# Routed experts computed on rows sorted by expert through DRAM, in 15 units of 512 rows

**Profiler page.** One profiled execution on the slowest core, in us unless ns is written; L12 is line 12 of the kernel. 1 busy time (PEld: TensorE's weight loads), 2 busy tenths in 40 slices (PEclk: granted clock), 3 DMA queues, 4 the chain that ended last, 5 costly groups with the idle time before them and its releaser, 6 DMA issues.

```text
span 1552.5 us, 22898 instructions
## 1 busy us (share of the span) xinstructions
PE 1479.8 (95%) x6972; PEld 1046.8 (67%) x6972; DVE 1235.1 (80%) x2221; ACT 1169.3 (75%) x2302; POOL 276.3 (18%) x233
## 2 busy tenths in 40 slices
PE   8999997899999999999999999999999996999998
PEld 6788885566656666666666666665665664788886
DVE  7977777687987888789689698798788876877776
ACT  5888884288678687787777867868777783888886
POOL 4400001432031030220212203203113021500000
PEclk8999998799999999999999999999999996999999
DMA  3411110110110101101101102011010110311111
GB/s 91 133 40 41 41 34 12 33 37 9 38 43 8 39 23 31 38 14 40 36 14 40 33 14 45 9 38 43 8 39 12 37 42 24 97 34 48 34 34 47
DMA packets 47941, 57.17 MB, mean 37 GB/s; under 512 B 14864, under 2 KB 30914, under 8 KB 45762
## 3 DMA queue, kind: packets, MB, share of 16 engines
q1 hardware_dynamic: 47840, 55.95, 13.8%
HBM read 37.32 MB, written 1.31 MB: 25 GB/s over the span
## 4 chain that ended last, share of the span: by engine, by line
PE 76%; DVE 8%; ACT 6%; issue 5%; DMA 4%; SPq 1%; POOL 0%; DVEq 0%; ACTq 0%; POOLq 0%
PE bank L1195 7%; PE bank L1122 6%; PE bank L1172 6%; PE bank L1197 6%; PE bank L1196 6%; PE bank L1173 6%; PE bank L1032 5%; PE bank L979 5%; PE bank L980 5%; PE bank L1034 5%; PE bank L1033 5%; PE bank L981 5%; PE bank L1094 4%; DVE w_hi L905 2%; DMA sums<-raw 2%
## 5 line engine op out<-in xcount | busy, mean ns | idle before, releaser
L652 ACT ACTIVATE hbuf<-bank 128x512 f32<-128x512 f32 (+3 forms) x640 | 342.6, 535 | 221.9 <-PE bank L1173 107.7
L905 DVE TENSOR_TENSOR w_hi<-hbuf,w_hi 128x512 fp32r<-128x512 f32 (+3 forms) x640 | 428.3, 669 | 99.8 <-ACT w_hi L654 58.8
L841 DVE TENSOR_REDUCE max_part<-bank 128x1 f32<-128x512 f32 (+3 forms) x640 | 378.5, 602 | 65.4 <-PE bank L1125 37.3
L654 ACT ACTIVATE w_hi<-bank 128x512 fp32r<-128x512 f32 (+3 forms) x640 | 340.2, 532 | 0.0
L574 ACT ACTIVATE hbuf<-bank,b1T 128x512 f32<-128x512 f32 x320 | 225.0, 703 | 57.8 <-PE bank L981 47.5
L799 DVE TENSOR_TENSOR q_rows_B<-hbuf,q_cross_B 128x512 fp32r<-128x512 f32 x160 | 115.1, 727 | 52.3 <-ACT q_cross_B L576 51.8
L799 DVE TENSOR_TENSOR k_rows_B<-hbuf,k_cross_B 128x512 fp32r<-128x512 f32 x160 | 114.6, 726 | 44.3 <-ACT k_cross_B L576 44.2
L1195 PE MATMUL bank<-w_hi,w_lo 128*65 128x512 f32 (+1 forms) x320 | 128.8, 403 | 13.5 <-DVE w_hi L905 11.8
L1122 PE MATMUL bank<-w_lo,w_hi 65*128 65x512 f32 (+2 forms) x320 | 138.9, 448 | 1.1 <-DVE max_part L841 0.5
L1172 PE MATMUL bank<-w_hi,w_lo 67*128 67x512 f32 (+1 forms) x320 | 127.5, 398 | 10.1 <-ACT w_hi L654 5.9
L1195 PE MATMUL bank<-w_hi,v_B 128*65 128x512 f32 (+1 forms) x320 | 124.2, 388 | 7.0 <-DVE w_hi L905 6.7
(11 more groups left out here) (155 smaller groups left out, 2856.7 us busy)
## 6 DMA issues: line engine op xcount, KB each, us to landing
qk_stage<-w_rows SPq DMA_DIRECT2D x64, 256.0 KB, 3.2
qk_stage<-in_L_ffn_W SPq DMA_DIRECT2D x28, 256.0 KB, 3.0
xnT_lo<-w_lo SPq DMA_DIRECT2D x8, 512.0 KB, 4.8
xnT_hi<-w_hi SPq DMA_DIRECT2D x8, 512.0 KB, 6.4
w_lo<-inv_row SPq DMA_DIRECT2D x32, 128.0 KB, 2.8
k_cross_B<-k_rows_B SPq DMA_DIRECT2D x8, 512.0 KB, 4.4
q_cross_B<-q_rows_B SPq DMA_DIRECT2D x8, 512.0 KB, 6.5
gate<-inv_row SPq DMA_DIRECT2D x32, 128.0 KB, 2.8
```

What stands on the lines that cost most here:

```text
L652: act.activation(prob[:, n % 2, 0:width], bank[n % 2][:, 0:width], ACT.Exp, scale=SCALE)
L654: act.activation(prob_hi[:, n % 4, 0:width], bank[n % 2][:, 0:width], ACT.Exp, scale=SCALE)\
L841: dve.reduce_max(max_part[:, i, part:part + 1], bank[ring[c % len(ring)]][:, 0:width], axis=AX.X)\
L905: dve.tensor_tensor(prob_lo[:, n % 2, 0:width], prob[:, n % 2, 0:width], prob_hi[:, n % 4, 0:width].bitcast(F32), ALU.subtract).then_inc(p ...
```

**Timings so far.**

- time, median of 3 runs: 1556.23 us (1555.43 to 1556.52)
- the profiled execution: 1554.25 us, span 1552.5 us
- mean granted TensorE clock: 0.973 of full speed
- busy share: PE 95%, DVE 80%, ACT 75%, POOL 18%
- chain that ended last: PE 76%, DVE 8%, ACT 6%, issue 5%, DMA 4%
- DMA: 57.17 MB, 47,941 packets

**Computes.**

```python
x = x + 0.5 * ffn(layernorm(x))
x = x + attention(layernorm(x))
x = x + 0.5 * ffn(layernorm(x))

def ffn(x):                      # 2 shared experts, 8 routed ones, top 2 of 8, hidden size 512
    sh = gelu(einsum('td,sdh->sth', xf, sW1) + sb1[:, None, :])
    shared = (einsum('sth,shd->std', sh, sW2) + sb2[:, None, :]).mean(axis=0)
    topk_vals, topk_idx = top_k(xf @ rW + rb, 2)
    w = sum(softmax(topk_vals)[:, :, None] * onehot(topk_idx), axis=1)      # zero for 6 of 8 experts
    h = gelu(einsum('td,edh->eth', xf, W1) + b1[:, None, :])
    y = einsum('eth,ehd->etd', h, W2) + b2[:, None, :]
    return shared + einsum('te,etd->td', w, y)
```

**Change tried.** Each token's row is put twice, once for each chosen expert, into a DRAM buffer `x_sorted` in which every expert's rows begin at a multiple of 512 (15 units of 512 rows always suffice). The place of a row comes from counts made by two matmuls and a scan on VectorE. The routed units load their 512 rows, their expert's split weights (1 MB, saved to DRAM in the first layer) and its biases; each output is transposed and scattered to `y_parts` by the token id that travels with the row, and at the end both parts of each token are loaded back, scaled and added. The shared experts run first (8 units). For the second expert layer no weights are split again. The diff, cut to its core; `NU` is 23, `SHARED` 8, `ROUTED` 15, `ROW` 129, `EARLY` 3:

```diff
+    ROUTED = (TOP * T - E) // BANK + E
+    RETURN_AT = {4: [0], 6: [1], 8: [2], 10: [3]}
+        def split_after(u):
+            if u < 2:
+                return [S + u]
+            if u == 4:
+                return [S + 2]
+            return [u - SHARED + S + EARLY] if SHARED <= u < SHARED + E - EARLY else []
...
         sync:
+            def load_raw(e):
+                if e >= 2:
+                    sp.wait_ge(w1_lo_ready, e - 2 + 1)
+                    sp.wait_ge(w2_lo_ready, e - 2 + 1)
...
+            def save_split(e):
+                sp.wait_ge(w1_lo_ready, e + 1)
+                sp.wait_ge(w2_lo_ready, e + 1)
+                sp.dma_start(w_split[e], split_at(e).bitcast(F32)).then_inc(w_saved[e], 16)
+            def load_unit(f, i):
+                u = SHARED + i
+                slot = slot_of(u)
+                if f == 0:
+                    sp.wait_ge(w_saved[S + min(i, E - 1)], 16)
+                before = last_unit_in(slot, u)
+                if before is not None:
+                    sp.wait_ge(y_added, f * NU + before + 1 + CR_YA)
+                e = sp.value_load(expert_u[0:1, i:i + 1], min_val=0, max_val=E - 1)
+                sp.dma_start(slots[slot].bitcast(F32), w_split[bass.ds(e + S, 1)].rearrange("o p c -> (o p) c"))\
+                sp.dma_start(bias_cols[:, slot, :], b_cols[bass.ds(e, 1)].rearrange("o p c -> (o p) c"))\
...
+                sp.dma_start(xs[i % XS], x_sorted[i * BANK:(i + 1) * BANK, :].rearrange("(a p) c -> p a c", p=P))\
+            def load_units(f):
+                sp.wait_ge(placed, f + 1)
+                sp.wait_ge(x_scattered, 16 * TOP * TILES * (f + 1))
...
+                for i in range(ROUTED):
+                    load_unit(f, i)
+                    e = S + EARLY + i
+                    if f == 0 and e < ALL:
+                        save_split(e)
+                        if e + 2 < ALL:
+                            load_raw(e + 2)
+            for e in range(2):
+                load_raw(e)
+            sp.wait_ge(consts_ready, 1)
+            sp.dma_start(x_sorted.rearrange("(a p) c -> p a c", p=P),
+                         filling[:].rearrange("p (o c) -> p o c", o=1).broadcast_to([P, ROUTED * GQ, ROW]))\
+            for e in range(S + EARLY):
+                save_split(e)
+                load_raw(e + 2)
...
+            load_units(0)
+            load_back(0)
...
         gpsimd:
+            def scatter_x(f):
...
+                for k in range(TOP):
+                    for a in range(TILES):
+                        pool.indirect_dma_start(x_sorted, bass.IndirectOffsetOnAxis(place_u[:, k, a:a + 1], 0),
+                                                x_rows[:, a, k, :], None).then_inc(x_scattered, 16)
+            def scatter_y(f, i):
+                pool.wait_ge(y_tok_copied, f * ROUTED + i + 1)
+                for a in range(GQ):
+                    pool.indirect_dma_start(y_parts, bass.IndirectOffsetOnAxis(row_u[:, i, a:a + 1], 0),
+                                            y_tok[i % 2][:, a, :], None, bounds_check=TOP * T - 1, oob_is_err=False)\
...
             rstd(0)
+            for e in range(S + EARLY):
+                lo_w1(e)
+                lo_w2(e)
+                if e == 0:
                     second_choice(0)
+            scatter_x(0)
+            for e in range(S + EARLY, ALL):
+                lo_w1(e)
+                lo_w2(e)
+            for i in range(ROUTED):
+                scatter_y(0, i)
             row_surroundings_A()
+            pool.wait_ge(xs_mm, ROUTED)
+            pool.dma_start(x_sorted[:, P:ROW].rearrange("(a p) c -> p a c", p=P),
+                           filling[:, P:ROW].rearrange("p (o c) -> p o c", o=1).broadcast_to([P, ROUTED * GQ, 1]),
             rstd(1)
...
-            pool.wait_ge(pv_mm, 2 * NS * (PAIRS - 1) + NS + CR_PV)
-            for e in range(T // HID):
-                split_w1(e)
             rstd(2)
-            pool.wait_ge(pv_mm, 2 * NS * PAIRS + CR_PV)
-            for e in range(T // HID, ALL):
-                split_w1(e)
...
+            second_choice(1)
+            scatter_x(1)
+            for i in range(ROUTED):
+                scatter_y(1, i)
...
         vector:
+            def add_routed(f, g):
...
+                dve.wait_ge(y_back_loaded[g], 32 * (f + 1))
+                for k in range(TOP):
+                    for t in range(g * GQ, g * GQ + GQ):
+                        ins = dve.scalar_tensor_tensor(
+                            out=resid[:, t, :], in0=y_back[:, TOP * g + k, (t - g * GQ) * P:(t - g * GQ + 1) * P],
+                            scalar=share[:, k, t:t + 1], in1=resid[:, t, :], op0=ALU.mult, op1=ALU.add)
...
         tensor:
+                for u in range(NU + 2):
+                    if u < NU:
+                        first_layer(u)
+                    if u == ROUTE_AT:
+                        route()
+                    if SHARED <= u + 1 < NU:
+                        turn_rows(u + 1 - SHARED)
+                    for g in RETURN_AT.get(u, []):
+                        return_shared(g)
+                    if 1 <= u < NU + 1:
+                        second_layer(u - 1)
+                    if SHARED <= u - 2 < NU:
+                        turn_output(u - 2 - SHARED)
```

More of the change, by code:

```diff
@@ L82, in macaron_kernel, with slot_of, last_unit_in @@
     PROJ = PIECES + T // BANK
-    W1_AHEAD = 2
-    WT_AT = [1, 2]
+    TOP = 2
+    SHARED = S * GROUPS
+    ROUTED = (TOP * T - E) // BANK + E
+    NU = SHARED + ROUTED
+    ROW = P + 1
+    NO_TOKEN = 1 << 20
+    SLOTS = 4
+    ROUTE_AT = 2
+    RETURN_AT = {4: [0], 6: [1], 8: [2], 10: [3]}
+    EARLY = 3
+    def slot_of(u):
+        if u < SHARED:
+            return u % S
+        return (u - SHARED + S) % SLOTS
+    def last_unit_in(slot, before):
+        return max((v for v in range(before) if slot_of(v) == slot), default=None)
     SPLIT_LAG = 1
@@ L135, in macaron_kernel @@
         gate = sb("gate", [P, 7, TILES, E])
+        share = sb("share", [P, TOP, TILES])
         rev = sb("rev", [P, E])
-        wT = latT[0:E, :]
         minus_half = sb("minus_half", [P, TILES])
@@ L257, in macaron_kernel, with scatters_of, loads_of @@
         UNITS = 2 * GROUPS
+        def split_after(u):
[4 more added lines that the diff above has]
+            return [u - SHARED + S + EARLY] if SHARED <= u < SHARED + E - EARLY else []
+        def scatters_of(f, i):
+            return 16 * GQ * (f * sum(j % 2 == i % 2 for j in range(ROUTED)) + i // 2 + 1)
+        def loads_of(f, u):
+            slot = slot_of(u)
+            routed = sum(slot_of(v) == slot for v in range(SHARED, u + 1))
+            before = sum(slot_of(v) == slot for v in range(SHARED, NU)) if f else 0
+            return 16 * (2 * (routed + before) + (1 if f and slot < S else 0))
         resid_flat = resid[:].rearrange("p a c -> p (a c)")
@@ new lines, in load_back @@
+            def load_back(f):
+                for i in range(ROUTED - 2, ROUTED):
+                    sp.wait_ge(y_scattered[i % 2], scatters_of(f, i))
+                for g in range(GROUPS):
+                    for k in range(TOP):
+                        at = k * T + g * BANK
+                        sp.dma_start(y_back[:, TOP * g + k, :].rearrange("p (a c) -> p a c", c=P),
+                                     y_parts[at:at + BANK, :].rearrange("(a p) c -> p a c", p=P))\
+                          .then_inc(y_back_loaded[g], 16)
@@ L396, in _ @@
             spread_inverse(PAIRS, -1)
-            for e in range(T // HID, ALL):
[L398 to L406, removed]
+            load_units(1)
+            load_back(1)
             for g in range(GROUPS):
-                sp.wait_ge(ffn_added, GROUPS + g + 1)
+                sp.wait_ge(y_summed, (GROUPS + g + 1) * TOP)
                 tiles = slice(g * GQ, g * GQ + GQ)
@@ new lines, in scatter_x @@
+            def scatter_x(f):
+                pool.wait_ge(placed, f + 1)
+                pool.wait_ge(x_rows_ready, f + 1)
+                pool.wait_ge(ids_reset if f else x_filled, 16)
+                for k in range(TOP):
+                    for a in range(TILES):
[6 more added lines that the diff above has]
+                                            y_tok[i % 2][:, a, :], None, bounds_check=TOP * T - 1, oob_is_err=False)\
+                        .then_inc(y_scattered[i % 2], 16)
@@ L560, in copy_xnT, with round_w1 @@
                         act.activation(xnT_hi[:, cols], bank[g][:], ACT.Copy).then_inc(xnT_rounded, 1)
+            def round_w1(e):
+                act.wait_ge(w1_loaded[e], 16)
+                if e >= S + 2:
+                    act.wait_ge(w_saved[e - 2], 16)
+                act.activation(parts(split_at(e))[0], w1_raw(e), ACT.Copy).then_inc(w1_hi_ready, 1)
             def ffn(f):
@@ L564, in ffn @@
                 act.wait_ge(b1T_ready, 1)
[L566 to L569, removed]
-                        for ht in range(HT):
[L571 to L585, removed]
```

(198 more changed lines are left out.)

300 lines of the change are left out of this document (155 added, 145 removed).

**Estimate beforehand.** TensorE was taken to set the pace inside an expert layer. 1556 - 187 + 33 + 20 + 35 + 25 + 82 + 36 + 15 + 20 - 13 = 1622 us, with overlap 1612 us; range 1540 to 1690 us.

**Outcome.** Slower: a run takes 5.5% more time than it did.

| | before | after |
|---|---|---|
| time, median | 1555.83 us | 1640.24 us (1638.19 to 1641.34) |
| ratio | | 1.0552, 95% interval 1.0533 to 1.0570 |
| span of the profiled execution | 1552.5 us | 1639.6 us |
| TensorE busy | 1479.8 us (95%) | 1339.9 us (82%) |
| mean granted clock | 0.973 | 0.908 |

The account below looks back on a forecast made before the run.

Parts of the forecast that it names:

- Serial order: First layer, routed units 1 to 5: each load issued after a split waiting for the unit before; 23 us instead of 6.6, +82 us.
- The waits for the scatters: 32 scatters of x at a guessed 1.2 us each end some 35 us after the first layer's shared units; second layer some 25 us.
- fill: First layer's start: 7,680 packets of 516 bytes queued ahead of the third expert's weights, 34 us; ACT stands in unit 0, +20 us.
- routing and second rows: Routing and second rows on DVE: +20 us in all.
- The pace: Routed units, both layers: eight transposes, two ACT copies and four scatters make a unit 6.6 us instead of 5.5, +33 us.
- The tails: End of each expert layer: last scatters, loading back and 32 additions, about +18 us each, +36 us in the sum.
- Reset of the ids: Reset of 7,680 ids from the POOL queue ahead of rstd(1): +15 us.
- Time returned: Before rstd(2): 13 us in which POOL split weights come back, -13 us.
- the waits overlap a little: Final step of the sum: overlap among the waits lowers 1622 us to 1612 us.
- The strongest way to the other side: Scatters under 1 us and a serial step of 15 us leave most of 187 us: 1530 us; faster overall had chance 0.22.

**Why the prediction was right.**

The forecast was 1612 us, slower by 56 us; measured were 1640 us, slower by 84 us, for the reason that it named as the largest. The direction and this reason were read from the program's order. That the sum came as near as it did is in part luck: its terms erred by up to 33 us, in both directions.

**The main cause.** In the first expert layer, the sync queue issued the load of each routed unit behind the saving of an expert's weights, and that save waited for splits which ScalarE, VectorE and POOL do only after the unit before. Five units took 25.3 us instead of 7.3, 90 us in all. With the loads issued ahead of the saves, and nothing else changed, the kernel took 1569.9 us instead of 1640.2: 69 us by the ratios. Without this order the change would have cost 1% instead of 5.5%, and it would still not have been faster: the waits for the scatters, the slower pace and the tails behind the last unit use up what the removed matmuls give.

**The whole ledger, from the two traces.** A unit took 5.5 us before (60 us x 24 / 262 matmuls). Each layer drops 17 units: -93.5 us. The first routed unit starts at 120.2 us in the first layer, when the kernel before had done 16 units and this one 8: +44 us; in the second, 84 us after the last rstd, 12.2 against 8: +23 us. The order: five times 25.3 - 7.34 us, +90 us. The pace of routed units, beyond that: +28 and +30 us. From the last unit to the end of the layer 38 us in each, where it was 9.7 and 7.6 us: +28 and +31 us. (A routed unit counts here from one transposing of rows to the next, so some 3 us of the last unit's matmuls fall to the tail.) The sum is -187 + 67 + 90 + 58 + 59 = +87 us, and the spans differ by 87.1 us.

**Serial order, forecast +82 us.** Right: 90 us. It was read from the program's order alone, and priced by a unit's work, two POOL splits and the bytes at 286 GB/s; 23 us a unit were forecast, 25.3 measured. The parts are less sure than their sum. The share put on bytes, 10 us a unit, was too large: the DMA engines were 16 to 46% busy from 120 to 240 us, and what stands in its place are waits, the queue's own issuing and a transfer of some 5 us. A split on POOL took 1.27 us, not 1.1. The low clock of the stretch (0.57 to 0.76, each matmul of the chain 0.43 us instead of 0.23) was forecast at 2 us a unit, and no run prices it.

**The waits for the scatters, forecast +35 and +25 us, with the start (fill +20, routing and second rows +20).** The two waits were right. The guess of 1.2 us a scatter was good: 0.96 us busy and 0.30 us between, 1.27 us from one to the next, and then 2.3 us to land. TensorE waited 35.9 and 27.1 us, and without the second layer's scatters of x the kernel was 27 us faster. But the start was counted twice: the four terms summed to 100 us, and what was lost was 67, so beside the two waits the starts cost 8 us in the first layer and gave back 4 in the second, where the fill and the routing had been put at 40. The fill took 27.9 us, not 34; it did hold ScalarE for 7.7 us. Yet moving the fill, or POOL's second choice behind the splits of the second expert, or both, moved nothing (1640.0, 1641.3 and 1639.7 us): the first scatter started at 70.8 to 72.4 us each time, and the first routed unit at 120 to 121 us. The Trainium skill, "DMA: Bandwidth & Descriptors", in the section "Anatomy of one DMA — SWDGE (gpsimd) path", gives a transfer issued from GpSimd a fixed cost of about 2 us; the 2.3 us to landing agree with it. What 32 scatters in a row cost, though, is POOL's own 1.27 us each.

**The pace, forecast 6.6 us a unit, +33 us.** Too small: 7.34 us, and +58 us with the slower units at each layer's start. The chain of the changed kernel from one unit to the next, in the second layer:

```profile
1542.66 0.44 PE bank L1295 x4
...
1545.90 0.44 PE bank L1304 x4
1546.33 0.67 issue
1547.01 0.47 PE bank L1202
...
1549.97 0.44 PE bank L1295 x4
```

The forecast allowed 1.1 us for everything new in a unit. The eight transposes take 0.88 us of it; 0.67 us of issue ahead of each unit's first matmul, and 0.24 us more for that matmul, were not in it. What holds TensorE in those 0.67 us no run here shows. POOL's four scatters a unit take 5.2 us and hide: without them a unit still took 7.34 us.

**The tails, forecast +36 us.** Too small: 59 us. In the second layer some 11 us of scatters stood behind the last output, then 2.1 us of landing, up to 5.8 us of loading back and 9.5 us of additions on VectorE. Without the output scatters in the second layer the kernel was 9 us faster, so they are a third of its 31 us.

**Reset of the ids, forecast +15 us.** Wrong: it kept POOL for 2.7 us, from 345.3 us on, and POOL was free again before VectorE's statistics for rstd(1) were ready, so it is off the chain. No run leaves it out alone.

**Time returned, forecast -13 us.** Wrong, and the misreading is worth knowing: the chain of the kernel before showed 13.21 us of "issue" ahead of POOL's rstd, and the forecast blamed POOL's splitting of weights. The waits of before, and then of after, have the same wait, for VectorE's statistics:

```profile
POOL stat L457 <- DVE stat L703: 13.2, 1, 13.2
```

```profile
POOL stat L575 <- DVE stat L844: 13.2, 1, 13.2
```

The splits are gone from this place in the changed kernel, and the wait is as long as before.

So the terms erred both ways: 33 us too much at the start, 15 and -13 us for things that cost or gave nothing, and 8, 25 and 23 us too little in the order, the pace and the tails. Together they are 21 us short. Another 10 us had been taken off because "the waits overlap a little"; the only overlap that the runs show is that 33 us at the start.

The strongest way to the other side was put at 1530 us, with a serial step of 15 us and scatters of under 1 us. By the forecast's own terms these two give about 40 us and 13 us, so 1560 us: still no gain. With the serial step at 10.2 us the kernel took 1569.9 us.

**What to carry to other kernels.**

When work is cut by data-dependent routing, price what must be known before the smaller work can start and what must be gathered after it: here 67 + 59 us of waiting at the two ends took two thirds of 187 us, and the pace of the routed units another 58. In a queue that one engine fills in order, look for an issue that waits for the present step and stands ahead of a load for the next: this order cost more than the two waits for 32 scatters (69 us by experiment, against 35.9 and 27.1 us of waiting), and moving a few lines gave it back. When several waits stand ahead of one point, here the first scatter, find the one that ends last; moving the others gave nothing. And before "issue" in a chain is put down to the engine's own work, look at the waits of the same stretch.

**What the runs showed of the hardware.**

An indirect DMA of 128 rows kept POOL for 0.96 us at the median, and the next started 1.27 us after it, in the changed kernel as in the variants. The 64 scatters of rows landed 2.3 us after issue at the median; the 120 scatters of outputs, most of them beside loads of weights, took 3.9 us (2.1 to 6.6). A plain DMA from POOL with 7,680 elements of 4 bytes kept it for only 2.7 us and landed after 14.7 us. One transfer of 7,680 rows of 516 bytes from SBUF to DRAM landed after 27.9 us (3,870 KB, some 140 GB/s), while 1 MB in rows of 8 KB, issued from the sync queue, landed in 5.0 us at the median. The Trainium skill, "DMA: Bandwidth & Descriptors", section "Bandwidth", has 6.15 us for 1 MB from HBM to SBUF issued from GpSimd; no run here moves 1 MB that way, and for this kernel's loads the 5.0 us decide.
